# A graph layer with experts: type weights rounded three tiles earlier, sort columns spread over sixteen tiles and a tail

### What is the reference?

```python
xn = layernorm(x)                                 # x: 1250 x 512
h_rel = einsum('ni,roi->rno', xn, W_rel)          # 8 edge types
msg = h_rel[edge_type, src]                       # 40000 edges
agg = segment_sum(msg, edge_type * N + dst)       # mean over each (type, dst)
x = x + xn @ W_self.T + sum_over_types(agg / max(cnt, 1)) + bias + linear_attention(xn)
logits = layernorm(x) @ gate_w + gate_b           # 8 experts, the best two
x = x + sum_over_best_two(weight * (relu(layernorm(x) @ w1 + b1) @ w2 + b2))
```

### What does the change do?

ScalarE squares and rounds the weights of types 2 to 7 ahead of tiles 0 and 1 of the type before, where it was tiles 3 and 4; for type 1 they stay at 3 and 4. VectorE's calls of `next_type` come at other pairs of ranks, and the last, for type 7, after the ranks and the small work behind them. The sort columns begin at tile 64: eight follow each of tiles 64 to 79, and the other 185 follow the last tile. ScalarE builds 2, 2 and 1 of the six large one-hots in successive batches as long as the tiles last, where it built 2 of each batch; in the tail it builds 2.

```diff
--- before.py
+++ after.py
@@ -59,15 +59,16 @@
     BACK = 8
     COLS = 6
     SORT = 2 * COLS
-    ACT_COLS = 2
+    ACT_COLS = (2, 2, 1)
     HT = R * NT
     RAW = 4
     H_BANKS = 3
     OFF_AT = NT + 5
     ROWS_AT = 2 * NT + 5
     AHEAD_T = 3
-    W_AT = 4
-    COLUMNS_FROM = 72
+    W_AT = (4,) + (1,) * (R - 1)
+    COLUMNS_FROM = 64
+    COLUMNS_PER_TILE = 8
     NO_TILE = float(P * 500)
     BIT = float(1 << 23)
     CONSTS = 28
@@ -392,13 +393,20 @@
         assert at[0] <= tiles_end, (at[0], tiles_end, nc.sbuf_base)
         y_ring = arena[:].rearrange("p a n -> p (a n)")[:, 0:TOPK * NT * D].rearrange("p (s d) -> p s d", s=TOPK * NT)
 
+        H_BATCHES = (HT - COLUMNS_FROM) * COLUMNS_PER_TILE // COLS
+
+        def act_cols(batch):
+            return min(ACT_COLS[batch % 3] if batch < H_BATCHES else max(ACT_COLS), EC - batch * COLS)
+
+        def act_cols_before(batch):
+            return sum(act_cols(n) for n in range(batch))
+
         def columns_after(n):
 
             if n < COLUMNS_FROM:
                 return range(0)
             n -= COLUMNS_FROM
-            tiles = HT - COLUMNS_FROM
-            return range(n * EC // tiles, (n + 1) * EC // tiles)
+            return range(n * COLUMNS_PER_TILE, (n + 1) * COLUMNS_PER_TILE)
 
         def h_bank(n):
             return bank[2 + n % H_BANKS]
@@ -687,14 +695,14 @@
                     act.wait_ge(steps_set, 1)
                     act.wait_ge(x_zeroed, 16 * 2)
                 at_least(act, oh_used, (batch - 1) * COLS)
-                at_least(act, step_hot_ready, batch * ACT_COLS)
-                cs = range(min(ACT_COLS, EC - batch * COLS))
+                at_least(act, step_hot_ready, act_cols_before(batch))
+                cs = range(act_cols(batch))
                 for c in cs:
                     j = batch * COLS + c
                     s.activation(step_dist[:, c, :], iota_h[:], ACT.Square, bias=nstep_f[:, j:j + 1]).then_inc(step_dist_ready, 1)
                 for c in cs:
                     j = batch * COLS + c
-                    act.wait_ge(step_dist_ready, batch * ACT_COLS + c + 1)
+                    act.wait_ge(step_dist_ready, act_cols_before(batch) + c + 1)
                     s.activation(oh_step[:, j % SORT, :], step_dist[:, c, :], ACT.Relu, scale=ndst_w[:, j:j + 1], bias=dst_w[:, j:j + 1]
                                  ).then_inc(step_hot_ready, 1)
 
@@ -703,9 +711,9 @@
                 r, t = divmod(n, NT)
                 if n == 2:
                     half_root(act, 0, 3)
-                if t == W_AT - 1 and r + 1 < R:
+                if t == W_AT[r] - 1 and r + 1 < R:
                     square(r + 1)
-                if t == W_AT and r + 1 < R:
+                if t == W_AT[r] and r + 1 < R:
                     round_type(r + 1, slice(0, KD))
                 if n < ACT_COUNTS // 2:
                     if n == 0:
@@ -725,6 +733,9 @@
                 if n + AHEAD_T < NT:
                     round_rows_of(n + AHEAD_T)
             copy_rest(HT - 1)
+            while batches * COLS < EC:
+                step_functions(batches)
+                batches += 1
 
 
             hots = [0]
@@ -890,7 +901,7 @@
                     pe.wait_ge(scale_ready, R)
                 if c == 0:
                     pe.wait_ge(oh_ready, batch + 1)
-                    pe.wait_ge(step_hot_ready, batch * ACT_COLS + min(ACT_COLS, EC - batch * COLS))
+                    pe.wait_ge(step_hot_ready, act_cols_before(batch) + act_cols(batch))
                 mm(bank[5][:, 0:STEPS], row_src[:, j % SORT, :], oh_step[:, j % SORT, :], start=(j == 0), stop=(j == EC - 1),
                    skip_group_check=True).then_inc(oh_used, 1)
 
@@ -908,7 +919,7 @@
                 h_tile(n)
                 if n == 0:
                     sum_squares(0)
-                if n % NT == W_AT + 1 and n // NT + 1 < R:
+                if n % NT == W_AT[n // NT] + 1 and n // NT + 1 < R:
                     sum_squares(n // NT + 1)
                 if n + AHEAD_T < NT:
                     transpose_tile(n + AHEAD_T)
@@ -925,6 +936,8 @@
                 for j in columns_after(n):
                     sort_column(j)
             h_rest(HT - 1)
+            for j in range(columns_after(HT - 1).stop, EC):
+                sort_column(j)
 
 
             pe.wait_ge(step_src_ready, 1)
@@ -1319,7 +1332,7 @@
                     dve.wait_ge(rank2, b + 1)
                     v.copy_predicated(slot_f[:], eq_h[:, q, :].bitcast(mybir.dt.int16), rank_f[:, q, :]).then_inc(slots_set, 1)
 
-            TYPE_AFTER = {7: 3, 14: 4, 21: 5, 28: 6, 36: 7}
+            TYPE_AFTER = {6: 3, 15: 4, 24: 5, 33: 6}
             for i in range(NB // 2):
                 if i in TYPE_AFTER:
                     next_type(TYPE_AFTER[i])
@@ -1350,12 +1363,13 @@
                 last = v.tensor_scalar(tile_pick[:, m, :], iota_f[:, 0:EC], tile_col[:, m:m + 1], None, ALU.is_equal)
             last.then_inc(steps_set, 1)
             dve.wait_ge(steps_set, 1)
+            next_type(R - 1)
 
 
             for batch in range((EC + COLS - 1) // COLS):
                 at_least(dve, oh_used, (batch - 1) * COLS)
                 columns = range(batch * COLS, min((batch + 1) * COLS, EC))
-                for j in columns[ACT_COLS:]:
+                for j in columns[act_cols(batch):]:
                     v.tensor_scalar(oh_step[:, j % SORT, :], iota_h[:], step_f[:, j:j + 1], dst_w[:, j:j + 1], ALU.is_equal, ALU.mult)
                 for j in columns:
                     last = v.tensor_scalar(row_src[:, j % SORT, :], iota_h[:, 0:P], row_f[:, j:j + 1], src_f[:, j:j + 1],
```

### Where does the old version spend its time?

How to read it: one execution, slowest core, us unless ns; L and a number is a source line. 1 busy time by engine, 2 the same in 40 slices (tenths; PEclk the granted TensorE clock), 3 DMA queues, 4 the chain that set the end, 5 groups by cost and what they waited for, 6 DMA issues and landing times.

```text
span 1278.3 us, 19389 instructions
## 1 busy us (share of the span) xinstructions
PE 1034.2 (81%) x4675; PEld 680.6 (53%) x4676; DVE 638.8 (50%) x1741; ACT 629.8 (49%) x1378; POOL 548.8 (43%) x427
## 2 busy tenths in 40 slices
PE   5989999976675977899999666450699997999992
PEld 4767777633332334343444333130588885888881
DVE  6979677889895111122334455763133331333335
ACT  5735555589896756687778988120011110111110
POOL 2100000000001777777776776175537099377113
PEclk9989999978877998999999899765799997999996
DMA  7494332200005777777776776603624375245225
GB/s 243 159 417 158 125 115 90 83 9 17 17 17 186 240 210 211 211 210 210 212 210 194 211 206 191 206 15 126 231 88 151 113 262 208 76 162 197 63 92 168
DMA packets 76919, 201.70 MB, mean 158 GB/s; under 512 B 9790, under 2 KB 10174, under 8 KB 76836
## 3 DMA queue, kind: packets, MB, share of 16 engines
q0 software_dynamic: 31728, 106.47, 27.5%
q1 hardware_dynamic: 36788, 79.03, 17.5%
q10 hardware_dynamic: 8320, 15.21, 3.4%
HBM read 150.79 MB, written 49.89 MB: 157 GB/s over the span
## 4 chain that ended last, share of the span: by engine, by line
PE 61%; DVE 15%; DMA 9%; issue 5%; ACT 4%; POOL 4%; POOLq 1%; DVEq 0%; SPq 0%; ACTq 0%
PE pair L849 7%; PE pair L851 7%; PE pair L850 7%; PE bank L849 7%; PE bank L851 6%; PE bank L850 6%; PE pair L974 5%; DMA work<-h_table,gidx 5%; DVE work L1361 4%; PE pair L975 4%; DVE work L1359 4%; ACT work L738 2%; PE bank L1117 2%; ACT dist L736 2%; POOL x_slots L607 1%
## 5 line engine op out<-in xcount | busy, mean ns | idle before, releaser
L582 POOL DMA_INDIRECT work<-h_table,gidx x313 | 296.9, 949 | 454.5 <-DVE gidx L1381 351.8
L974 PE MATMUL pair<-work 128*128 x392 | 155.7, 397 | 73.0 <-SPq L479 28.4
L736 ACT ACTIVATE dist<-iota_f,ndst 128x128 f32<-128x128 f32 x392 | 153.5, 392 | 22.5 <-PE pair L976 11.0
L738 ACT ACTIVATE work<-dist,ones 128x128 f16<-128x128 f32 x392 | 157.4, 401 | 12.7
L820 ACT ACTIVATE hT_hi<-bank 128x512 fp32r<-128x512 f32 x54 | 32.4, 600 | 265.5 <-PE bank L1117 265.5
L975 PE MATMUL pair<-work 128*128 x392 | 154.6, 394 | 0.0
L1392 DVE TENSOR_SCALAR count_f<-pair,w_scale 128x1 f32<-128x1 f32 x80 | 17.5, 218 | 255.4 <-PE pair L976 255.2
L595 POOL TENSOR_TENSOR weights<-w_raw,weights 128x4096 fp32r<-128x4096 f32 x16 | 144.0, 9001 | 1.3
L974 PEld LDWEIGHTS pair<-work 128*128 128x128 f16 x392 | 38.5, 98 | 176.3 <-issue 166.9
L592 POOL TENSOR_SCALAR weights<-w_raw 128x4096 fp32r<-128x4096 f32 x16 | 58.2, 3640 | 138.5 <-DMA w_raw<-in_w 107.5
L894 PE MATMUL bank<-work 128*128 128x392 bf16 x313 | 76.3, 391 | 46.2 <-DVE work L1361 45.5
(11 more groups left out here) (277 smaller groups left out, 2084.6 us busy)
## 6 DMA issues: line engine op xcount, KB each, us to landing
w_raw<-in_w SPq DMA_DIRECT2D x16, 2048.0 KB, 11.5
h_table<-stage SPq DMA_DIRECT2D x80, 256.0 KB, 2.0
wrel_raw<-in_w_rel_t SPq DMA_DIRECT2D x7, 1024.0 KB, 10.4
x_slots<-work POOLq DMA_DIRECT2D x1, 6912.0 KB, 27.0
y_slots<-work POOLq DMA_DIRECT2D x1, 6912.0 KB, 46.4
xs<-x_slots ACTq DMA_DIRECT2D x27, 256.0 KB, 2.9
y_slots<-y_sb ACTq DMA_DIRECT2D x27, 256.0 KB, 2.0
work<-h_table,gidx POOLq DMA_INDIRECT x313, 3.7
```

What stands on the lines that cost most here:

```text
L582: g.indirect_dma_start(msg[:, slot, :], None, h_table, bass.IndirectOffsetOnAxis(ap=gidx[:, t:t + 1], axis=0)).then_inc(gathered[slot], 16)
L736: s.activation(dist[:, t % 2, :], iota_f[:, 1:P + 1], ACT.Square, bias=ndst[:, t:t + 1]).then_inc(dist_ready, 1)
L738: s.activation(oh_dst[:, t % GRP, :], dist[:, t % 2, :], ACT.Relu, scale=-1.0, bias=ones[:, 0:1]).then_inc(ohd_ready, 1)
L974: mm(agg[:, one, :], hot, msg[:, bass.ds(slot, 1), 0:D], start=False, stop=False, skip_group_check=True)
```

### How long did it take before?

| | |
|---|---|
| median of three runs | 1277.19 us |
| the profiled execution | 1280.09 us, span 1278.3 us |
| TensorE matmuls busy | 1034.2 us (81%) |
| VectorE busy | 638.8 us (50%) |
| ScalarE busy | 629.8 us (49%) |
| GpSimd busy | 548.8 us (43%) |
| granted clock, mean | 0.917 of full speed |
| 200 to 250 us: TensorE / VectorE / ScalarE busy | 50.00 / 44.31 / 23.92 us, clock 1.00 |
| 300 to 350 us: the same | 33.97 / 43.67 / 43.86 us, clock 0.86 |

### What happened to the run time?

New time over old: 0.9872, so faster.

The changed kernel takes 1261.95 us (median of four runs, 1261.09 to 1263.38) against 1278.05 us for the kernel before, run beside it (median of four; the 1277.19 us of the table further up is the median of three of them): a ratio of 0.9872, 95% interval 0.9851 to 0.9892, so some 16 us faster. The prediction was 1253 us with a range of 1245 to 1263.

A forecast was written before the change was run, and what follows sets the result against it. Everything behind the sort waits for it: TensorE paces sixteen tiles to near 297 us, VectorE the 73 us tail, so the sort ends near 371, not 397.8. About 26 us, less 2 for ScalarE, later stages unchanged: 1253 us, range 1245 to 1263.

The forecast's parts named there:

- 27.9 us of waits: VectorE before the sort: 24.0 us for rounded weights and 3.9 us for squared sums; nearly all should go.
- the first batch: VectorE's first one-hots for the sort columns: begun at 252.66 us before, forecast to begin near 225.
- the strongest way to be slower: VectorE's waits don't shrink: TensorE stands at tile 64 until about 258, sort ends near 401; 1281 us, slower 0.03.
- The reason that the prediction gave: If the waits stay, sixteen tiles with columns let VectorE idle where the eight before kept it busy.
- the end of the sort: Last sort matmuls, which all later stages wait for: forecast near 371 us against 397.8 before, about 26 us sooner.
- the columns of tile 64 are through at: TensorE at the first sort columns: tile 64 ends near 228.6 us, then eight columns take 1.35 us.
- tiles 65 to 79 with eight columns each: TensorE sets the pace: 3.1 us a tile plus 1.35 us for eight columns, 4.45 us a tile, ending near 297.
- the tail of 185 columns: Behind the last tile: some ten columns prepared, the others at VectorE's 2.50 us per six, 73 us, then last products.
- a batch that is ready: At the end of tile 64, near 228.6 us, TensorE finds the first one-hots already built.
- The 2 us that the prediction took off for ScalarE: In the sort, 2 us off the gain because ScalarE makes a tile's copies and a batch's functions in turn.
- the forecast gain of 24 to 26 us: Whole kernel: about 26 us from the sort's earlier end, before the 2 us taken off for ScalarE.

### Why was the prediction right in direction and 9 us too hopeful?

**The main cause.** The sort of the 313 columns began sooner on both engines that it needs. VectorE built its first one-hots at 228.14 us instead of 252.66 (24.5 us sooner), because the weights it had waited 24.0 us for were now rounded three tiles earlier (its waits for squared sums fell by 1.2 us, and it came to the ranks 0.8 us later); and TensorE took the first columns behind tile 64 instead of tile 72, so that it was there to empty the ring. From VectorE's first one-hot to the last sort matmul it then took 153.7 us instead of 145.2. So 24.5 - 8.5 = 16.0 us were left, the sort ended at 381.85 instead of 397.82, and the kernel took 1261.95 us instead of 1278.05. Everything from the gathers on lasted as long as before: 870.9 us from the copy of the gather indices to the end in both traces.

**Neither half does it alone.** With the early roundings but the columns back behind tiles 72 to 79 the kernel took 1277.92 us, a ratio of 0.9992 (0.9981 to 1.0003): VectorE filled the ring and stood 24.45 us for TensorE, and the sort ended at 398.7 us. With the columns behind tiles 64 to 79 but the roundings late it took 1287.69 us, a ratio of 1.0067: TensorE stood 25.35 us for VectorE, and the sort ended at 407.4 us.

**Right: the waits of VectorE go.** The prediction said that nearly all of its 27.9 us of waits for rounded weights and squared sums would go and that the first batch would begin near 225 us. The waits for rounded weights went altogether. VectorE kept 2.7 us of waiting for squared sums, came to the bucket offsets ahead of the ranks 0.8 us later than before (80.77 against 80.00), and began at 228.14. This error of 3 us was not what held TensorE at tile 64: VectorE's part of the first batch was done at 230.7 us, before tile 64 was (below).

**Right: the strongest way to be slower needs the late waits.** The prediction gave 1281 us for the case that the waits stay. With the late roundings put back the kernel took 1287.69 us, on that side and further out. The reason that the prediction gave was seen too: VectorE waited 17.7 us for the ring in that run and 12.4 us in the kernel before. The tiles ended at 329.9 us where the prediction had 327, and the 185 columns behind them took 77.5 us instead of 74, so the sort ended at 407.4 and not near 401.

**Wrong by its size: the end of the sort, 371 us forecast, 381.9 measured.** Three terms of the sum were too small:

| term | forecast | measured | too small by |
|---|---|---|---|
| the columns of tile 64 are through at | 230.0 | 235.4 | 5.4 us |
| tiles 65 to 79 with eight columns each | 66.8 | 68.2 | 1.4 us |
| the tail of 185 columns | 74 | 78.2 | 4.2 us |

- *Tile 64.* The prediction held that TensorE would meet a batch that is ready. It did not: the two batches for its first eight columns waited for ScalarE's part. What ScalarE needed for them was complete at 225.3 us, but ScalarE works its list in order and came to them at 230.08, behind a copy of tile 63 and one of tile 62. TensorE was through with tile 64 near 232.1, waited 0.45 and 1.22 us for ScalarE's two parts, and had its eighth column at 235.4. The Trainium skill, page "PSUM — Partial Sum Buffer", section "Engine vs sequencer instructions", calls ScalarE's queue strictly first in, first out, and this trace agrees. Another 3.3 us of the 5.4 are that tile 64 itself came later; most of that arose in the first 30 us (the last section).
- *The tiles.* 4.55 us a tile against 4.45, which was nearly right: TensorE set the pace.
- *The tail.* The prediction counted some ten columns as prepared when it begins, a batch every 2.50 us from then on, and about 1 us for the last products. Only four were prepared: the ring held VectorE until 297.69, and it began the next batch at 303.00, just before the tiles ended at 303.65. That is one batch more, 2.5 us. ScalarE had the last tile's copies first and released the next two groups of six at 306.96 and 309.40, after 2.43 and 0.87 us of idle TensorE; in VectorE's batches this left gaps of 0.5 and 0.4 us, and from 311.55 on it ran them without a gap. The last seven columns took 2.47 us, 1.5 us more than the sum had, at a granted clock of 0.54 (in the trace of before they took 1.70). Together that is 4.9 us, less the 0.7 us by which VectorE's batch began ahead of the tail.

The 2 us that the prediction took off for ScalarE were nearly right: TensorE's waits for it at tile 64 and the gaps in VectorE's batches at the tail come to 2.6 us. What the sum left out or took too small is the later tile 64 (3.3 us), the batch that was not prepared (2.5), the last columns (1.5) and the pace of the tiles (1.4). The forecast time was 9 us too low, and the forecast gain of 24 to 26 us half as large again as the 16 us measured.

**What the change gave back.** The 8.5 us by which the sort got longer are read from VectorE: it waited 17.5 us for TensorE to free the ring, where it had waited 12.4 us (5.1 us more); it built seven more of the large one-hots at 0.375 us (2.6 us), since ScalarE took one instead of two in every third batch; and the last seven columns took 0.8 us more (2.47 against 1.70). In the list of waits of the kernel before, answering to the 17.5 us:

```profile
DVE work L1359 <- PE bank L894: 12.4, 7, 3.3
```

16.7 of the 17.5 us lie ahead of 304 us, while the tiles last. With twelve columns a tile instead of eight, VectorE's waits fell from 17.5 to 3.8 us and the kernel to 1247.68 us, 14.3 us less. So eight a tile leave VectorE, the engine that the tail hangs on, idle beside a TensorE that sets the pace; the prediction saw this idling (as the reason why late waits would cost time) but did not count what it was worth.

### What carries over to other kernels?

When one engine builds what another consumes through a short ring, moving one end earlier can buy nothing until the other is moved too (here 1277.92 and 1287.69 us alone, 1261.95 together, 1278 before): read when the builder could start and when the consumer first takes something, and the later one is the start. Then choose how many items follow each tile so that the builder's time for them equals the tile's time with them (here 2.5 us for six against 3.1 us and 0.17 us an item, which meet near twelve; only eight and twelve were run); too few leave the builder idle, and what it did not build then stands alone behind the tiles. At both seams, where the items begin and where the tiles end, count the in-order work of the third engine that has a share in each item.

### What did the runs show of the hardware that was not expected?

Tile 64 ended 3.3 us later than in the trace of before, and 3.0 us of that were there at the end of tile 1, in the first 30 us, where the change moves nothing. Timeline of TensorE, first before, then after: the last product of tile 0, the first matmul behind it, and the last matmul of tile 1:

```profile
19.25 0.39 PE L851 MATMUL pair<-wrel_lo,xnT_hi 128*128 128x512 f32 x1
...
21.92 0.66 PE L855 MATMUL pair<-ident,xn 128*128 128x128 f32 x4 [2.16 <-DVE xn L1184]
...
25.19 0.39 PE L867 MATMUL pair<-stage,minus_inv 128*128 128x512 f16 x1
```
```profile
20.45 0.58 PE L862 MATMUL pair<-wrel_lo,xnT_hi 128*128 128x512 f32 x1
...
23.30 0.66 PE L866 MATMUL pair<-ident,xn 128*128 128x128 f32 x4 [2.16 <-DVE xn L1197]
...
28.15 0.39 PE L878 MATMUL pair<-stage,minus_inv 128*128 128x512 f16 x1
```

The first 1.4 us were there at the end of tile 0, 1.2 of them from its matmuls. In the trace of before five of its twelve matmuls took 0.63 us or more, one 0.53 and the last six 0.40; in the trace after eleven took 0.63 us or more and the last 0.58. The granted clock reads 1.00 there in both, so the record does not show why. The next 1.6 us arose in tile 1. Windows of 2 us (busy of TensorE, its weight loads, VectorE, ScalarE, GpSimd, granted clock, DMA share, GB/s), first before, then after:

```profile
24.00:26.00 2.00, 2.00 (x12) 1.50 (x11) 1.97 (x6) 0.90 (x4) 0.00 (x0) 1.00 0.00 0
26.00:28.00 2.00, 2.00 (x11) 1.60 (x10) 1.04 (x5) 2.00 (x7) 0.00 (x0) 1.00 0.24 91
```
```profile
24.00:26.00 2.00, 2.00 (x7) 1.55 (x6) 2.00 (x5) 1.67 (x5) 0.00 (x0) 0.56 0.00 0
26.00:28.00 2.00, 2.00 (x7) 1.50 (x5) 1.58 (x6) 0.00 (x0) 0.00 (x0) 0.58 0.00 0
```

Both traces show TensorE idle for 2.16 us behind tile 0. After it the clock stayed at 2.4 GHz in the one and fell to 1.2 GHz for part of tile 1 in the other, where a matmul of 512 columns took 0.63 us instead of 0.40. The traces of all three experiments show the fall too, between 22 and 28 us (0.50 to 0.66 in windows of 2 us); that of the kernel before is the only one without it. There is one trace of each kernel, so whether the change has a part in this stays open; nothing that it edits runs before that point.

With the columns spread and the roundings late, TensorE had no matmul from 231.6 to 256.9 us. It was granted 0.52 of its clock from 235 to 255 us and 0.50 in the 7 us after, where its first six columns took 2.12 us instead of 1.15, and 0.81 from 262 to 265 us, when it was at work again. The Trainium skill, page "TensorE: Matmul & The Clock Gate", part 1, says that "the default state is throttled, and activity releases the throttle"; the trace agrees.
